# Sparse experts of the second layer: hidden units computed with tokens as columns, from a copied weight block

## What was changed

g and h are computed transposed: the weights of 128 hidden units are the stationary operand and the tokens are the moving one, so that hidden units come out on the partitions, in four blocks of 128 columns. The biases are then per-partition scalars, added inside Silu and inside the product. The four transposes back and the copy out of PSUM behind them are gone. W1, W0 and the biases of an expert lie together in `we`; VectorE copies the 1032 columns of the tile's expert to `mine` one tile ahead. PSUM banks of `x` and `y` are double, `hT` is triple. The bias tensor that was loaded broadcast (4608 KB) shrinks to 136 columns per expert.

```diff
+COLS = 1024 + 8
+ROW = COLS + P
             def up(j):
                 expert[j] = pe.value_load(k.owner[0:1, 0, j:j + 1], min_val=0, max_val=7 * 512)
                 pe.wait_ge(x_read, j + 1)
-                pe.matmul(g_ps[j % 2][:, :], xsT[:, j % 2, :], k.w1[:, bass.ds(expert[j], 512)], start=True, stop=True)
-                pe.matmul(h_ps[j % 2][:, :], xsT[:, j % 2, :], k.w0[:, bass.ds(expert[j], 512)], start=True, stop=True)
+                pe.wait_ge(mine_ready, j + 1)
+                for i, ps, read, full in ((0, g_ps, silu_done, g_full), (1, h_ps, hh_done, h_full)):
+                    if j >= 2:
+                        pe.wait_ge(read, j - 1)
+                    for c in range(C):
+                        last = pe.matmul(ps[j % 2][:, c * P:(c + 1) * P], mine[:, j % 2, 512 * i + c * P:512 * i + (c + 1) * P],
+                                         xsT[:, j % 2, :], start=True, stop=True)
+                    last.then_inc(full, 1)
-            def turn(j):
-                    last = pe.transpose(t_ps[j % 2][:, c * P:(c + 1) * P], hh[:, j % 2, c * P:(c + 1) * P], k.ident[:, :])
...
@@ scalar
+                act.wait_ge(mine_ready, j + 1)
+                act.wait_ge(g_full, j + 1)
+                for c in range(C):
+                    last = act.activation(sg[:, j % 2, c, :], g_ps[j % 2][:, c * P:(c + 1) * P], ACT.Silu,
+                                          bias=mine[:, j % 2, 1024 + c:1024 + c + 1])
-                    act.copy(hT[:, i % 2, :, :].rearrange("p c s -> p (c s)"), t_ps[i % 2][:, :]).then_inc(t_read, 1)
...
@@ vector
+            def take(j):
+                shift[j] = v.value_load(k.owner[0:1, 1, j:j + 1], min_val=0, max_val=7 * ROW)
+                if j >= 2:
+                    v.wait_ge(hh_done, j - 1)
+                v.tensor_copy(mine[:, j % 2, :], k.we[:, bass.ds(shift[j], COLS)]).then_inc(mine_ready, 1)
+            def hidden(j):
+                v.wait_ge(h_full, j + 1)
+                v.wait_ge(silu_done, j + 1)
+                if j >= 3:
+                    v.wait_ge(y_full, j - 2)
+                for c in range(C):
+                    last = v.scalar_tensor_tensor(hT[:, j % 3, c, :], h_ps[j % 2][:, c * P:(c + 1) * P],
+                                                  mine[:, j % 2, 1024 + C + c:1024 + C + c + 1], sg[:, j % 2, c, :], ALU.add, ALU.mult)
+                last.then_inc(hh_done, 1)
...
+            take(0)
             for j in range(TILES + 2):
+                if j + 1 < TILES:
+                    take(j + 1)
                 if j < TILES:
+                    hidden(j)
-                    v.tensor_tensor(g1[:, j % 2, :], g_ps[j % 2][:, :], k.bb[:, bass.ds(shift[j], T)], ALU.add)
-                    v.tensor_tensor(h1[:, j % 2, :], h_ps[j % 2][:, :], k.bb[:, bass.ds(shift[j] + T, T)], ALU.add)
                 if j >= 2:
                     finish(j - 2)
-                if j < TILES:
-                    v.tensor_tensor(hh[:, j % 2, :], h1[:, j % 2, :], sg[:, j % 2, :], ALU.mult).then_inc(hh_done, 1)
```

More of the change, by code:

```diff
@@ L943 @@
 TILES = 39
-ROW = 1152
+COLS = 1024 + 8
+ROW = COLS + P
 def project_and_place(nc, k, tag, scale, parts, table, spare_dram, name_dram):
@@ L1163, in sparse_ffn @@
         xsT = ph.sb("xsT", [P, 2, P])
[L1164 to L1170, removed]
+        mine = ph.sb("mine", [P, 2, COLS])
+        sg = ph.sb("sg", [P, 2, C, P])
+        hT = ph.sb("hT", [P, 3, C, P])
+        g_ps, h_ps, x_ps, y_ps = (ph.banks(s, 2) for s in ("g", "h", "x", "y"))
         xs_in = [k.xs0_in] + [ph.sem(f"xs_in{i}") for i in range(1, 3)]
-        x_full, x_read, g_full, g_read, silu_done, h_full, h_read, hh_done, t_full, t_read, y_full, y_read = (
-            ph.sem(s) for s in ("x_full", "x_read", "g_full", "g_read", "silu_done", "h_full", "h_read", "hh_done",
-                                "t_full", "t_read", "y_full", "y_read"))
+        x_full, x_read, g_full, silu_done, h_full, hh_done, y_full, y_read, mine_ready = (
+            ph.sem(s) for s in ("x_full", "x_read", "g_full", "silu_done", "h_full", "hh_done", "y_full", "y_read",
+                                "mine_ready"))
         row_in, scattered, weighed = ph.sem("row_in"), ph.sem("scattered"), ph.sem("weighed")
@@ L1208, in bring @@
                     pe.wait_ge(xs_in[j // THIRD], 16)
-                if j:
-                    pe.wait_ge(x_read, j)
-                pe.transpose(x_ps[:, 0:P], xs(j), k.ident[:, :]).then_inc(x_full, 1)
+                if j >= 2:
+                    pe.wait_ge(x_read, j - 1)
+                pe.transpose(x_ps[j % 2][:, 0:P], xs(j), k.ident[:, :]).then_inc(x_full, 1)
             def up(j):
@@ L1215, in up, with down @@
                 pe.wait_ge(x_read, j + 1)
[L1216 to L1222, removed]
-            def turn(j):
+                pe.wait_ge(mine_ready, j + 1)
[6 more added lines that the diff above has]
+                    last.then_inc(full, 1)
+            def down(j):
                 pe.wait_ge(hh_done, j + 1)
                 if j >= 2:
-                    pe.wait_ge(t_read, j - 1)
+                    pe.wait_ge(y_read, j - 1)
                 for c in range(C):
-                    last = pe.transpose(t_ps[j % 2][:, c * P:(c + 1) * P], hh[:, j % 2, c * P:(c + 1) * P], k.ident[:, :])
[L1230 to L1237, removed]
+                    last = pe.matmul(y_ps[j % 2][:, 0:P], hT[:, j % 3, c, :],
                                      k.w2[:, bass.ds(expert[j] + c * P, P)], start=(c == 0), stop=(c == C - 1))
@@ L1246, in _ @@
                     up(j)
-                if 1 <= j <= TILES:
-                    turn(j - 1)
                 if j >= 2:
@@ L1257, in brought @@
                     act.wait_ge(h_full, j - 1)
-                act.copy(xsT[:, j % 2, :], x_ps[:, 0:P]).then_inc(x_read, 1)
+                act.copy(xsT[:, j % 2, :], x_ps[j % 2][:, 0:P]).then_inc(x_read, 1)
             brought(0)
-            for j in range(TILES + 1):
+            for j in range(TILES):
                 if j + 1 < TILES:
                     brought(j + 1)
-                if j < TILES:
[L1265 to L1273, removed]
-                    act.copy(hT[:, i % 2, :, :].rearrange("p c s -> p (c s)"), t_ps[i % 2][:, :]).then_inc(t_read, 1)
+                act.wait_ge(mine_ready, j + 1)
+                act.wait_ge(g_full, j + 1)
+                if j >= 2:
+                    act.wait_ge(hh_done, j - 1)
+                for c in range(C):
+                    last = act.activation(sg[:, j % 2, c, :], g_ps[j % 2][:, c * P:(c + 1) * P], ACT.Silu,
+                                          bias=mine[:, j % 2, 1024 + c:1024 + c + 1])
+                last.then_inc(silu_done, 1)
         @block.vector
@@ L1281, in finish @@
             def finish(j):
                 v.wait_ge(y_full, j + 1)
-                v.tensor_tensor(xs(j), y_ps[:, 0:P],
-                                k.bb[:, bass.ds(shift[j] + 2 * T, P)], ALU.add).then_inc(y_read, 1)
+                v.tensor_tensor(xs(j), y_ps[j % 2][:, 0:P],
+                                k.we[:, bass.ds(shift[j] + COLS, P)], ALU.add).then_inc(y_read, 1)
+            take(0)
             for j in range(TILES + 2):
+                if j + 1 < TILES:
+                    take(j + 1)
@@ L1287, in _ @@
                 if j < TILES:
[L1288 to L1296, removed]
@@ L1297, in _ @@
-                    v.tensor_tensor(h1[:, j % 2, :], h_ps[j % 2][:, :], k.bb[:, bass.ds(shift[j] + T, T)], ALU.add)\
-                        .then_inc(h_read, 1)
+                    v.wait_ge(mine_ready, j + 1)
+                    hidden(j)
                 if j >= 2:
                     finish(j - 2)
-                if j < TILES:
-                    v.wait_ge(silu_done, j + 1)
-                    v.wait_ge(h_read, j + 1)
-                    v.tensor_tensor(hh[:, j % 2, :], h1[:, j % 2, :], sg[:, j % 2, :], ALU.mult).then_inc(hh_done, 1)
@@ L3099, in program @@
             k.owner = c2.enter_context(nc.sbuf_tensor("owner", [1, 2, TILES], I32))
-            k.w0, k.w1 = (c2.enter_context(nc.sbuf_tensor(n, [P, 8 * 512], F32)) for n in ("w0", "w1"))
+            k.we = c2.enter_context(nc.sbuf_tensor("we", [P, 8 * ROW], F32))
+            by_expert = k.we[:, :].rearrange("p (e c) -> p e c", e=8)
             k.w2 = k.xn_pair[:, 0:8 * 512]
-            k.bb = c2.enter_context(nc.sbuf_tensor("bb", [P, 8 * ROW], F32))
-            weights = [(k.w1[:, :], d["f1_w1"]), (k.w0[:, :], d["f1_w0"]),
-                       (k.bb[:, :], bc(d["f1_bb"].unsqueeze(0), [P, 8 * ROW])), (k.w2, d["f1_w2"])]
+            weights = [(by_expert[:, :, 0:512], d["f1_w1"].rearrange("p (e c) -> p e c", e=8)),
+                       (by_expert[:, :, 512:1024], d["f1_w0"].rearrange("p (e c) -> p e c", e=8)),
+                       (by_expert[:, :, 1024:ROW], d["f1_bb"]), (k.w2, d["f1_w2"])]
             parts = nc.dram_tensor("parts1", (2, 3, P, N), BF16, kind="Internal").ap()
@@ L3190, in laid_out @@
```

(3 more changed lines are left out.)

## The program it belongs to

```
h = jnp.einsum('td,edh->eth', xf, W0) + b0[:, None, :]
g = jax.nn.silu(jnp.einsum('td,edh->eth', xf, W1) + b1[:, None, :])
y = jnp.einsum('eth,ehd->etd', h * g, W2) + b2[:, None, :]
out = jnp.einsum('te,etd->td', combine.reshape(n * s, NUM_EXPERTS), y)
```

## The kernel as it stood

| | |
|---|---|
| median of 3 runs (lowest, highest) | 1974.85 us (1969.9, 1976.41) |
| profiled execution: its own time, its span | 1978.25 us, 1976.4 us |
| expert stage: first transpose of a tile | at 587.15 us |
| W2 matmuls (L1237), first to last start | 597.0 to 715.9 us |
| TensorE busy in 610 to 660 us, granted clock | 50.00 us of 50, 1.00 |
| VectorE, ScalarE, GpSimd busy in the same 50 us | 35.76, 21.41, 18.78 us |
| VectorE L1292, L1297, L1304, 128x512, mean each | 692, 691, 682 ns |
| VectorE L1283, 128x128, mean | 291 ns |
| ScalarE Silu L1268 128x512, copy L1274 128x512, copy L1258 128x128 | 632, 569, 266 ns |
| GpSimd scatter L1184, mean | about 1.15 us |

### Profiler output for the unedited kernel

How to read it: one execution, slowest core, us unless ns; L and a number is a source line. 1 busy time by engine, 2 the same in 40 slices (tenths; PEclk the granted TensorE clock), 3 DMA queues, 4 the chain that set the end, 5 groups by cost and what they waited for, 6 DMA issues and landing times. The chain is left out here.

```text
span 1976.4 us, 32804 instructions
## 1 busy us (share of the span) xinstructions
PE 1804.1 (91%) x9914; PEld 999.3 (51%) x9914; DVE 1469.5 (74%) x4406; ACT 967.7 (49%) x2260; POOL 905.5 (46%) x1311
## 2 busy tenths in 40 slices
PE   6499997699989948898799999999999999999998
PEld 4233333455546634343466666644455555555544
DVE  6578886677757765998477678568877777777788
ACT  3258785376754426221577777733333333433332
POOL 1637772076633321111277777745444455433441
PEclk9579999699999977999899999999999999999999
DMA  8462223433451029950766566311311342423211
GB/s 285 138 137 33 39 31 65 99 78 106 83 159 29 21 70 160 178 127 0 187 184 166 151 168 182 86 63 46 96 62 62 120 138 84 139 83 102 63 33 33
DMA packets 240592, 201.92 MB, mean 102 GB/s; under 512 B 26883, under 2 KB 223016, under 8 KB 239782
## 3 DMA queue, kind: packets, MB, share of 16 engines
q1 hardware_dynamic: 222614, 171.43, 35.6%
q0 software_dynamic: 17376, 28.29, 5.6%
q10 hardware_dynamic: 432, 0.10, 0.0%
HBM read 116.87 MB, written 82.89 MB: 101 GB/s over the span
## 5 line engine op out<-in xcount | busy, mean ns | idle before, releaser
L2871 DVE SCALAR_TENSOR_TENSOR x<-f_m,f_gs,x 128x128 f32<-128x128 f32 x1024 | 304.8, 343 | 60.4 <-PE f_m L2696 52.9
L515 DVE TENSOR_REDUCE a_nmax<-a_s 128x1 f32<-128x512 f32 (+3 forms) x512 | 276.7, 585 | 83.2 <-PE a_s L321 36.5
L2238 POOL TENSOR_SCALAR a_lg<-a_lg,a_rinv 128x256 f32<-128x256 f32 (+1 forms) x256 | 226.3, 901 | 94.2 <-DVE a_rinv L2275 93.9
L2696 PE MATMUL f_m<-f_wo,f_oT 128*128 128x512 f32 x512 | 248.2, 595 | 0.9
L2644 POOL DMA_INDIRECT f_yg<-yslot,slot x160 | 152.5, 953 | 190.5 <-PE f_s L2730 106.7
L432 ACT ACTIVATE a_pT<-a_st 128x512 f32<-128x512 f32 (+3 forms) x512 | 227.6, 519 | 20.5 <-PE a_st L344 6.6
L318 PE MATMUL a_s<-t_kp,t_qp 96*128 96x512 bf16 (+3 forms) x512 | 166.5, 360 | 12.8 <-DVEq L499 12.6
L341 PE MATMUL a_st<-t_qp,t_kp 99*128 99x512 bf16 (+3 forms) x512 | 163.0, 353 | 2.0 <-ACT a_pT L432 1.2
L2696 PEld LDWEIGHTS f_m<-f_wo,f_oT 128*128 128x128 f32 x512 | 96.0, 190 | 125.6 <-issue 111.2
L2824 ACT COPY f_pT<-f_t 128x512 f32<-128x512 f32 x128 | 75.2, 588 | 167.4 <-PE f_t L2738 127.4
L2871 DVE SCALAR_TENSOR_TENSOR f_val<-f_m,gate,f_val 128x128 f32<-128x128 f32 x336 | 113.2, 343 | 39.7 <-PE f_m L2696 27.4
(11 more groups left out here) (428 smaller groups left out, 3757.3 us busy)
## 6 DMA issues: line engine op xcount, KB each, us to landing
a_band<-band SPq DMA_DIRECT2D x64, 512.0 KB, 5.8
band<-s_hole SPq DMA_DIRECT2D x16, 1032.0 KB
band<-a_rows SPq DMA_DIRECT2D x64, 256.0 KB, 5.6
yslot<-f_ys SPq DMA_DIRECT2D x45, 256.0 KB
f_xs<-spare_rows SPq DMA_DIRECT2D x9, 832.0 KB
w_gate_up<-f_wgu_in SPq DMA_DIRECT2D x4, 1536.0 KB, 14.5
t_qp<-parts SPq DMA_DIRECT2D x192, 32.0 KB
t_kp<-parts SPq DMA_DIRECT2D x192, 32.0 KB
```

Of the source, the lines that this page charges most:

```text
L515: v.tensor_reduce(nmax[:, h % 4, qt:qt + 1], s_ps[(b * H * QT + u) % R][:, 0:n], AX.X, ALU.max, negate=True)\
L2238: last = pool.tensor_scalar(lg[:, g % 2, half, p, c0:c0 + n], lg[:, g % 2, half, p, c0:c0 + n], rinv[:, g % 2, p, qt:qt + 1], None, ALU.mult)
L2696: pe.matmul(ps[:, :], left, w, start=True, stop=True).then_inc(full, 1)
L2871: ins = v.scalar_tensor_tensor(out, ps[:, e * P:(e + 1) * P], gate, out, ALU.mult, ALU.add)
```

## A guess before measuring

The prediction took TensorE to bound the kernel where the change acts: a tile goes from 3.16 to about 2.81 us, 39 x 0.35 = 13.7 us go, and filling and draining gain about 1 us. It gave 1961 us, range 1956 to 1972 us.

## Measured

The edit saved 0.85% of the run time.

The changed kernel takes 1957.08 us (median of 5 runs, 1950.17 to 1961.54); the kernel before took 1974.93 us beside it (median of 5, 1969.9 to 1976.41). The ratio is 0.9915, with a 95% interval of 0.9900 to 0.9931: 17.8 us less by the medians, 13.6 to 19.7 us by the interval.

What follows compares the result with a forecast made beforehand.

Steps and rivals of the forecast that it cites:

- TensorE bounds the stage: Expert stage: TensorE, busy in all of 610 to 660 us, sets the tile time, 3.16 us before, about 2.81 us after.
- the g and h products: Expert stage, TensorE: sixteen passes of 128 columns with a weight load each, 1.80 us a tile, 0.08 us more than before.
- VectorE needs 2.4 us a tile: Expert stage: four products of at most 0.34 us, the b2 addition of 0.29 us and a 0.7 us copy of 1032 columns.
- ScalarE needs 1.8 us: Expert stage, per tile: four Silus of at most 0.39 us each and a copy of 0.27 us.
- the loop from one up product over Silu, product and copy to the second next: Expert stage: 0.9 + 1.6 + 1.4 + 0.3 + 0.7 us and hand-overs of some 0.4 us, 5.3 us for two tiles, under 5.6.
- filling and draining: Expert stage, start and end of its run of tiles: they lose a step, about 1 us gained.
- the stages ahead and behind only shift: Stages before and behind the expert stage: they should only shift; no size was given.
- the smaller bias load was not waited for: Load of the biases: the smaller load was not waited for; no size was given.
- The way to the other side: Expert stage: slow copy, held up beside the scatter, gives 3.3 us a tile, about 1981 us; slower by over 0.3%: chance 0.05.

Runs made afterwards that it cites:

- the second pair of profiled executions: Changed kernel and kernel before, both measured again without an edit: 1960.23 us beside 1972.54 us, ratio 0.9934; profiled spans 1958.8 and 1962.7 us.

## Looking back

### Why the prediction was right

The forecast was 1961 us, 13.9 us less, because TensorE sets the pace of the expert stage and 39 tiles would go from 3.16 us to 2.81 us. The changed kernel took 1957.08 us, ratio 0.9915 (0.9900 to 0.9931), and 1960.23 us when measured again, ratio 0.9934 (0.9916 to 0.9952).

The main cause is TensorE's own work: the four transposes of the product, 0.43 us in each of 39 tiles, are gone, and 0.07 us of dearer g and h products came in their place. With four transposes that nobody reads put back into the changed kernel, it took 1970.97 us against 1970.40 us for the kernel before (ratio 1.0007, 0.9990 to 1.0023), and the tile went from 2.79 to 3.23 us. The old form with only one of its four transposes gained 12.4 us.

Step by step:

- That TensorE bounds the stage: right. It was busy in all of 610 to 660 us before and after, at a granted clock of 1.00.
- That the g and h products, as sixteen passes of 0.112 us each, cost 1.80 us: right, 1.79 us. They had cost 1.72 us as four passes of 512 columns, 0.1075 us for each 128 columns. A weight load of 128 columns is shown with 192 ns, longer than the 112 ns between two passes, and runs beside them; TensorE's weight loads went from 33.90 to 50.00 us busy out of 50. The Trainium skill, "TensorE: Matmul & The Clock Gate", "Back-to-back issue gap", says that the spacing in a stream of such pairs is set by both operations and gives about 81 ns for 128 columns. The rows here show 112 ns for these float32 passes, and the measurement decides.
- That VectorE needs 2.4 us a tile, 0.7 us of it for the copy of the weight block: the copy took 0.70 us, the sum was too high. Four products in a row took 1.13 us, not 4 x 0.34 = 1.37, so VectorE has 1.13 + 0.28 + 0.70 = 2.11 us. The estimate added durations of operations that overlap. The copy moves 1032 columns in 698 ns, while 512 columns took 692 ns in an addition that reads PSUM and 682 ns in a product of two tensors in SBUF. That agrees with the Trainium skill, "VectorE: DVE Perf Modes", "Mode 2×_2P — use both read ports for one tensor": a float32 copy from SBUF to SBUF runs at two results a cycle, an operation that reads PSUM or has two input tensors can't.
- That ScalarE needs 1.8 us: too high for the same reason, 1.14 us for the four Silus and 0.27 us for the copy, 1.41 us.
- That the loop from one up product over Silu, product and copy to the second next takes 5.3 us and stays under two tiles (5.6 us): it does stay under, but was put too high. The copy ends 1.13 us ahead of its use, so the loop takes 2 x 2.79 - 1.13 = 4.45 us. That the room comes from the copy running one tile ahead is shown: with the copy made just before its use each tile took 4.70 us, and the kernel 2035.86 us. These three sums missed on the safe side, and cost the forecast nothing only because none of them bounds.
- That filling and draining gain about 1 us: from the first transpose to the last b2 addition it went from 129.1 to 114.2 us, 14.9 us, and in the second pair of profiled executions from 130.1 to 114.2 us, 15.9 us, where 39 x 0.37 is 14.4; so 0.5 and 1.5 us. Part of it is given back behind it, which the forecast left out: the last three scatters of GpSimd now queue up one behind the other, and the last one starts 1.3 us after the last b2 addition instead of 0.6. From that addition to the next layer it took 17.1 and 17.3 us before, 18.0 and 17.5 us after. From the first transpose to the next layer's first operation 14.0 and 15.7 us remain. The forecast of 1961 us also left its own 1 us out of the sum: 1974.85 - 13.7 - 1 is 1960.
- That the stages ahead and behind only shift, and that the smaller bias load was not waited for: right but for some 0.7 us. With 4 MB of broadcast load put back the kernel took 1952.83 us, no more than without. But the stretch from the first layer's first output product (at about 190 to 200 us) to the expert stage takes 387.7 to 388.5 us in five profiled executions of the changed kernel and its variants, and 387.1 to 387.3 us in three of the old form; no run shows what causes it.
- The nearness to the median is in part luck. An execution differs from the next by more than the miss in layers that nobody touched: the kernel before reached the expert stage at 587.2 us once and at 576.9 us another time. The first median was 4 us below the forecast, the second 1 us. The expert stage shows 14.0 and 15.7 us, both inside the 13.6 to 19.7 us that the interval of the first comparison allows; what lies between them and its 17.8 us by the medians was not traced to the change.
- The way to the other side (a copy of 1.2 us or more, held up beside GpSimd's scatter) didn't come. The copy took 0.70 us and started 0.3 us late in only 2 of the tiles between 610 and 690 us, inside its 1.13 us of room.

### What to carry to other kernels

Where TensorE has no idle time, count its passes from start to start and ask which of them only turn data round. Here swapping the stationary and the moving operand made the product come out in the form that the next matmul wants, and the price, four times as many weight loads for g and h, was 0.07 us a tile against 0.43 us saved. The extra copy that the swap needed cost nothing, but only because it runs one tile ahead: without that it cost 1.91 us a tile, five times the gain of 0.37. Durations of short operations in a row must not be added up to see whether an engine keeps pace; four of 344 ns took 1.13 us.

### What the runs showed of the hardware

VectorE's copy and GpSimd's scatter seem to hold each other up. In the kernel with four unused transposes nearly every copy starts late. Here it starts 0.67 us after the b2 addition ahead of it has started, where 0.22 us is usual in the changed kernel; timeline:

```profile
656.88 0.28 DVE L1287 TENSOR_TENSOR f_rest<-f_y,we 128x128 f32<-128x128 f32 x1
657.44 0.96 POOL L1182 DMA_INDIRECT yall<-f_rest,f_owner_row  x1 [2.27 <-DVE f_rest L1287]
...
657.55 0.70 DVE L1273 COPY f_mine<-we 128x1032 f32 x1 [0.39 <-issue]
```

Over 610 to 690 us of that kernel, VectorE's waits (what waited, what ended it: us in all, times, longest):

```profile
DVE f_mine L1273 <- issue: 9.8, 24, 0.7
```

In the changed kernel the same wait comes to 0.6 us in 2 tiles. In the others the copy starts ahead of the scatter, and then the scatter is the longer one, 1.19 us instead of 0.96 (timeline of the kernel after):

```profile
641.36 0.70 DVE L1271 COPY f_mine<-we 128x1032 f32 x1
...
641.70 1.19 POOL L1182 DMA_INDIRECT yall<-f_rest,f_owner_row  x1 [1.59 <-DVE f_rest L1285]
...
644.49 0.96 POOL L1182 DMA_INDIRECT yall<-f_rest,f_owner_row  x1 [1.60 <-DVE f_rest L1285]
644.51 0.71 DVE L1271 COPY f_mine<-we 128x1032 f32 x1 [0.30 <-issue]
```

The order of the records doesn't tell which holds up which: in both kernels the scatter starts 0.56 us after the b2 addition has started, and a late copy, 0.22 us after it as usual, would have been ahead of the scatter. Nor is a copy needed for the longer scatter: in the kernel before, which has no such copy, it takes 1.16 us beside VectorE's product (at 642.97 us) and 0.96 us at the end, where VectorE is idle (at 716.86 us). The Trainium skill, "SBUF — State Buffer", "SBUF: two separate sides", says that a VectorE operation in a two-port mode and a GpSimd operation take a shared pair of ports by an exclusive lock, whoever starts first, for the whole instruction. The late copies and the longer scatters would fit such a lock. The extent doesn't: a late copy starts 0.01 to 0.11 us after a scatter of 0.96 us has begun (in two tiles 0.45 us after one of 1.3 us), and runs beside it, not behind its end. No run here isolated this.

One kernel's executions differ ahead of the stage, by 10.3 us between the two profiled ones of the kernel before. Of these, 2.2 us arise where TensorE is busy throughout and its granted clock rises at another time: it stood at 0.50 over all of 110 to 130 us in the one and at a mean of 0.77 in the other. The other 8.1 us were there by the first layer's attention, and no run isolated their cause.
